# Converting sixteen FFN weight slabs ahead of the first token block, in a postnorm transformer layer with a mixture of experts

## The chip, the cores and the metric

The program runs on the 8 cores of one Trainium2 chip. Each core takes one of eight sequences (4096 tokens of width 1024) with its own copy of all the work, and no core talks to another. The metric is the device time of the slowest core, in microseconds (us).

## The reference, cut to what matters

```
# per sequence, x is [4096, 1024]
h  = layernorm(x) ; spec = h @ W_to.T                  # 1024 -> 512 (real, imag)
scan over time: (sr, si) decayed, rotated, clipped     # 256 complex channels
x2 = x + 0.1 * (spectral_out @ W_from.T)
h  = layernorm(x2) @ W_ffn1.T + b1                     # 1024 -> 4096
h  = gelu(h) @ W_ffn2 + b2                             # 4096 -> 1024
x  = layernorm(x + x2 + 0.1 * h)
# experts, all 8 computed for each token, weighted by a top-2 router
out = sum_e w[e] * ((silu(x @ gate_e.T) * (x @ up_e.T)) @ down_e.T)
x  = layernorm(x + out)
```

All weights arrive as float32; the kernel multiplies them as bf16.

## The kernel before

**Tiling.** Activations lie transposed, channels on the 128 partitions, tokens along the row. The 4096 tokens of a core are taken in 8 blocks of T = 512 (`i` or `j`, 0 to 7). A block goes through: its chain (LN1, the product with W_to, the scan, the product with W_from, giving X2), then LN3, then FFN1 (8 slabs of weights, L629), FFN2 (8 slabs, L662), a layernorm, the router, and the 8 experts (4 slabs gate/up and 2 slabs down each, L774 and L814). The chain of block i+1 is cut into steps that are slipped between the expert slabs of block i; the chain of block 0 has nothing beside it and stands ahead of everything.

**Weights.** A slab is 128 partitions x 4096 bf16, 1 MB, and one slab feeds 32 matmuls of 128x512. There are 16 slabs for the FFN and 48 for the experts. They pass through RING, four slots of 1 MB. The first time a slab is wanted it is only there as float32, and `prepass_unit` makes it: a first slot takes half of the float32 matrix by 4 DMAs and a second slot the other half by 4 more (L257), VectorE casts the first half (L288) and ScalarE the second (L286) into a third slot, and that slot is written to a bf16 scratch tensor in HBM (L292). The third slot is also what the matmuls read. In later blocks `emit_slab_load` finds the key in `scr_ready` and reads the bf16 slab back with one DMA of 1 MB (L369):

```
if key not in scr_ready:
    srcs, dram = _scr_srcs(key)
    ms_cs, mw, jo, oslot = prepass_unit(srcs, dst_dram=dram)
    scr_ready[key] = mw
    ring_free[jo] = [mw]
    return jo, oslot, ms_cs
```

**Order.** There is no scheduler. Each engine runs its instructions in the order in which the Python code appends them (`q[eng]`), with waits on semaphores between them. SP issues every DMA of this story, and so also works in one row: the 8 reads of a unit, then a wait for both casts, then the write, then the reads of the next unit. Each engine's row is blocked by whatever its first instruction waits for.

**What is ahead of block 0's chain.** VectorE builds the cosine and sine tables (L232 to L246), then casts its halves of W_to and W_from (L271, L269). ScalarE casts the other halves (L267), and then runs ahead: the bf16 copies and the squares of LN1 of block 0 (L499, L508), whose sums TensorE makes with a matrix of ones (L505, L513). VectorE takes up LN1 at L521 and needs the sum of squares at L524. LN3 before the first FFN has the same form at L389, L394, L397, L402, L410, and its last instruction for each of 8 chunks is L449.

Of the kernel before, what the change touches and what calls it, by code (L numbers as in the profile page):

```python
# [29 lines left out]
def build(stop_stage="full"):  # L30
# [34 lines left out]
    with es:  # L65
# [51 lines left out]
        def w(eng, ms):  # L117
            if ms is None:
                return
            if isinstance(ms, list):  # L120
                for m in ms:
                    w(eng, m)
                return
            sk, v = ms
            q[eng].append(lambda E, s=sems[sk], vv=v: E.wait_ge(s, vv))
# [8 lines left out]
        def opi(eng, sk, fn):  # L134
            cnt[sk] += STEP[sk]
            v = cnt[sk]
            q[eng].append(lambda E, fn=fn, s=sems[sk], st=STEP[sk]: fn(E).then_inc(s, st))
            if eng in DRAIN_ENGS:
                q[eng].append(lambda E: E.drain())  # L139
            return (sk, v)  # L140
# [10 lines left out]
        def xc(buf, k, width=T):  # L151
            return buf[:, k * width:(k + 1) * width]
# [5 lines left out]
        def ring_slot():  # L158
            j = ring_idx[0] % NRS
            ring_idx[0] += 1  # L160
            ms = ring_free[j]
            ring_free[j] = None
            return j, RING[:, j * 4096:(j + 1) * 4096], ms

        def ring_set_free(j, ms):
            if isinstance(ring_free[j], list):
                ring_free[j] = ring_free[j] + [ms]
            else:
                ring_free[j] = ms

        def slot_dma(j, fn):
            return opd("sync", "R%d" % j, fn)
# [75 lines left out]
        def prepass_unit(srcs, dst_sb=None, dst_dram=None, scale=None, ncols=2048):  # L248
            halves = []
            for hv in range(len(srcs)):  # L250
                jj, slot, msf = ring_slot()
                w("sync", msf)
                g = srcs[hv].shape[0]
                gc_ = ncols // g
                ms_rd = None
                for gg in range(g):
                    ms_rd = slot_dma(jj, lambda E, d=slot.bitcast(F32)[:, gg * gc_:(gg + 1) * gc_], s=srcs[hv][gg]: E.dma_start(out=d, in_=s))  # L257
                halves.append((jj, slot, ms_rd))
            CENG = (("vector", "V"), ("scalar", "S"))
            if dst_sb is not None:  # L260
                ms_cs = []
                for hv, (jj, slot, ms_rd) in enumerate(halves):
                    eng, sk = CENG[hv % 2]
                    w(eng, ms_rd)
                    dstap = dst_sb[:, hv * ncols:(hv + 1) * ncols]
                    if eng == "scalar":
                        ms_c = opi(eng, sk, lambda E, d=dstap, s=slot.bitcast(F32)[:, 0:ncols], sc=(scale or 1.0): E.activation(out=d, in_=s, func=AF.Copy, scale=sc))  # L267
                    elif scale is None:
                        ms_c = opi(eng, sk, lambda E, d=dstap, s=slot.bitcast(F32)[:, 0:ncols]: E.tensor_copy(out=d, in_=s))  # L269
                    else:  # L270
                        ms_c = opi(eng, sk, lambda E, d=dstap, s=slot.bitcast(F32)[:, 0:ncols], sc=scale: E.tensor_scalar(out=d, in0=s, scalar1=sc, scalar2=None, op0=OP.mult))  # L271
                    ring_set_free(jj, ms_c)
                    ms_cs.append(ms_c)
                return ms_cs, None
            jo, oslot, msfo = ring_slot()
            ms_cs = []
            for hv, (jj, slot, ms_rd) in enumerate(halves):
                eng, sk = CENG[hv % 2]
                w(eng, ms_rd)
                if hv == 0:  # L280
                    w(eng, msfo)
                else:
                    w(eng, msfo)
                dstap = oslot[:, hv * ncols:(hv + 1) * ncols]
                if eng == "scalar":
                    ms_c = opi(eng, sk, lambda E, d=dstap, s=slot.bitcast(F32)[:, 0:ncols]: E.activation(out=d, in_=s, func=AF.Copy))  # L286
                else:
                    ms_c = opi(eng, sk, lambda E, d=dstap, s=slot.bitcast(F32)[:, 0:ncols]: E.tensor_copy(out=d, in_=s))  # L288
                ring_set_free(jj, ms_c)
                ms_cs.append(ms_c)  # L290
            w("sync", ms_cs)
            ms_wr = slot_dma(jo, lambda E, d=dst_dram, s=oslot[:]: E.dma_start(out=d, in_=s))  # L292
            return ms_cs, ms_wr, jo, oslot
# [13 lines left out]
        def emit_xload(i, extra=None):  # L307
# [9 lines left out]
        ms_wto, _ = prepass_unit(  # L317
            [wtoR[0:4], wtoR[4:8]],
            dst_sb=WTO[:], scale=0.1)
        ms_wfr, _ = prepass_unit(  # L320
            [wfromR[0:2], wfromR[2:4]],
            dst_sb=WFR[:])
# [9 lines left out]
        scr_ready = {}  # L332

        def _scr_srcs(key):
            if key[0] == "w1":
                fr = key[1]
                return ([w1R[0:4, :, fr * 512:(fr + 1) * 512],
                         w1R[4:8, :, fr * 512:(fr + 1) * 512]],
                        scr_w1[fr])
            if key[0] == "w2":  # L340
                fr, kr = key[1] // 4, key[1] % 4
                return ([w2R[kr * 8:kr * 8 + 4, :, fr * 512:(fr + 1) * 512],
                         w2R[kr * 8 + 4:kr * 8 + 8, :, fr * 512:(fr + 1) * 512]],
                        scr_w2[key[1]])
            if key[0] == "gu":
                _, e, fr = key
                return ([guR[e, 0:4, :, fr * 512:(fr + 1) * 512],
                         guR[e, 4:8, :, fr * 512:(fr + 1) * 512]],
                        scr_gu[e, fr])
            _, e, fr = key  # L350
            return ([dpR[e, 0:4, :, fr * 512:(fr + 1) * 512],
                     dpR[e, 4:8, :, fr * 512:(fr + 1) * 512]],
                    scr_dp[e, fr])
# [326 lines left out]
        prev_out_so = [None]  # L680
        pending_p2 = [None]

        for s in make_chain(0):
            s()

        for i in range(NT):
            t0 = i * T
            x2_last = st["x2_7"]
            ms_ln3, _, _, ln3_bf, _ = emit_ln(lambda k: xc(X2, k), i % 2, gv=G3V, bv=B3V, src_ready=x2_last)
# [168 lines left out]
def _get_nc(stop_stage):  # L858
    if stop_stage not in _CACHE:
        _CACHE[stop_stage] = build(stop_stage)  # L860
    return _CACHE[stop_stage]
# [37 lines left out]
```

How the kernel before makes its waits and increments, by code:

```python
        def w(eng, ms):  # L117
            if ms is None:
                return
            if isinstance(ms, list):
                for m in ms:
                    w(eng, m)
                return
            sk, v = ms
            q[eng].append(lambda E, s=sems[sk], vv=v: E.wait_ge(s, vv))
# [8 lines left out]
        def opi(eng, sk, fn):  # L134
            cnt[sk] += STEP[sk]
            v = cnt[sk]
            q[eng].append(lambda E, fn=fn, s=sems[sk], st=STEP[sk]: fn(E).then_inc(s, st))
            if eng in DRAIN_ENGS:
                q[eng].append(lambda E: E.drain())
            return (sk, v)
# [1 line left out]
        def opd(eng, sk, fn):  # L142
            cnt[sk] += STEP[sk]
            v = cnt[sk]
            q[eng].append(lambda E, fn=fn, s=sems[sk], st=STEP[sk]: fn(E).then_inc(s, st))
            return (sk, v)
```

## Time and profile before

| | |
|---|---|
| time of the kernel, median of 3 runs | 5533.13 us (5530.28 to 5536.56) |
| the profiled execution, its own time | 5537.49 us |
| its span, core 0, the slowest | 5535.9 us |
| spans of the other seven cores | 5500.3 to 5523.5 us |
| TensorE busy | 4155.7 us, 75% of the span |
| VectorE busy | 1982.0 us, 36% |
| ScalarE busy | 1046.7 us, 19% |
| mean granted TensorE clock, core 0 | 0.872 |
| HBM read / written | 625.09 MB / 83.89 MB |

The span is the time from the first to the last instruction of a core. The granted clock is given as a share of full speed: 0.50 is 1.2 GHz and 1.00 is 2.4 GHz, and what lies between is a mean over a stretch that holds both. Busy shares are averages over stages that are limited by different things, so the rows below are taken from single stretches of time.

### The profile page before, as it was taken

What the parts mean: (1) busy time and instruction counts of PE and PEld (TensorE: products, weight loads), DVE (VectorE), ACT (ScalarE), POOL (GpSimd) and SP (SyncE); (2) the same over time, 40 slices, a digit from 0 to 9 for tenths busy, and PEclk for the clock granted to TensorE, in tenths of its full rate; (3) what the DMA queues carried; (4) which work ended last, traced back from release to release, by engine and by line L of the source; (5) the groups of instructions that cost most, each with busy time, mean ns of one, the idle gap of its engine ahead of it and who ended that gap; (6) DMA issues with size and microseconds to landing.
All of it is one profiled execution on the core that took longest, in us unless ns stands there. A gap on an engine that the chain in (4) does not pass through costs nothing.

```text
span 5535.9 us, 55479 instructions; the slowest of 8 cores (5500.3 to 5535.9 us)
## 1 busy us (share of the span) xinstructions
PE 4155.7 (75%) x17472; PEld 1770.7 (32%) x17824; DVE 1982.0 (36%) x2879; ACT 1046.7 (19%) x1559; POOL 467.6 (8%) x391
## 2 busy tenths in 40 slices
PE   1475556666899678976899578976899578976897
PEld 0122222222334233432344233432344233432343
DVE  4313432232443235332443235332443235332333
ACT  1223112231211221121211221121201221121111
POOL 0001000000201010100201010100211010100210
PEclk7687778778999789988999789988899789988898
DMA  2275666634233233314234223324233233323332
GB/s 62 99 243 175 187 191 237 236 121 152 103 126 137 84 114 113 139 69 152 99 123 144 84 107 114 137 76 152 99 122 142 80 114 114 132 81 137 114 144 92
DMA packets 178010, 712.62 MB, mean 129 GB/s; under 512 B 28609, under 2 KB 28737, under 8 KB 112194
## 3 DMA queue, kind: packets, MB, share of 16 engines
q1 hardware_dynamic: 168770, 708.95, 36.3%
q8 instruction: 156, 2.56, 0.2%
q10 hardware_dynamic: 8960, 0.10, 0.1%
q14 instruction: 124, 1.02, 0.1%
HBM read 625.09 MB, written 83.89 MB: 128 GB/s over the span
## 4 chain that ended last, share of the span: by engine, by line
PE 61%; DVE 17%; DMA 6%; ACT 5%; SPq 5%; issue 4%; DVEq 1%; ACTq 1%; POOL 0%; POOLq 0%
PE PB L774 27%; PE PB L814 14%; PE PB L629 8%; PE PB L662 7%; SPq L257 4%; DMA RING<-guT 3%; ACT RING L286 2%; DVE ZS L442 2%; DVE PB L415 1%; DMA RING<-dpT 1%; DVE UPE L787 1%; PE PB L394 1%; PE PB L602 1%; DVE PRD L793 1%; DVEq L139 1%
## 5 line engine op out<-in xcount | busy, mean ns | idle before, releaser
L774 PE MATMUL PB<-BFIN,RING 128*128 128x512 bf16 x8024 | 1870.0, 392 | 192.0 <-ACT RING L286 119.7
L774 PEld LDWEIGHTS PB<-BFIN,RING 128*128 128x128 bf16 x8192 | 815.9, 101 | 1227.4 <-issue 336.9
L814 PE MATMUL PB<-PRD,RING 128*128 128x512 bf16 x4016 | 962.6, 399 | 242.3 <-DVE PRD L793 140.2
L629 PE MATMUL PB<-BFIN,RING 128*128 128x512 bf16 x2000 | 510.9, 414 | 420.0 <-DMA RING<-scr_w 216.2
L787 DVE TENSOR_TENSOR UPE<-PB,CBE 128x512 f32<-128x512 f32 x512 | 354.2, 692 | 1038.6 <-PE PB L774 1008.8
L814 PEld LDWEIGHTS PB<-PRD,RING 128*128 128x128 bf16 x4096 | 411.6, 102 | 788.0 <-issue 363.4
L820 DVE TENSOR_TENSOR ACC<-PB,ACC 128x512 f32<-128x512 f32 x512 | 354.1, 692 | 698.1 <-PE PB L814 666.7
L793 POOL TENSOR_TENSOR PRD<-SG,UPE 128x512 bf16<-128x512 bf16 x256 | 297.4, 1162 | 2907.7 <-DVE UPE L787 2833.1
L781 ACT ACTIVATE SG<-PB 128x512 bf16<-128x512 f32 x512 | 303.7, 598 | 1026.6 <-PE PB L774 1019.4
L662 PE MATMUL PB<-G,RING 128*128 128x512 bf16 x2008 | 466.7, 388 | 24.2 <-ACT RING L286 10.9
L629 PEld LDWEIGHTS PB<-BFIN,RING 128*128 128x128 bf16 x2048 | 212.0, 104 | 717.7 <-issue 516.1
L662 PEld LDWEIGHTS PB<-G,RING 128*128 128x128 bf16 x2048 | 198.1, 99 | 275.7 <-issue 58.8
L672 DVE SCALAR_TENSOR_TENSOR X<-PB,X 128x512 f32<-128x512 f32 x64 | 44.3, 692 | 649.0 <-PE PB L662 649.0
L759 ACT ACTIVATE CBE<-PB 128x512 f32<-128x512 f32 x64 | 38.2, 597 | 1141.6 <-PE PB L756 1141.6
L431 POOL TENSOR_TENSOR ACC<-X,MEANT 128x512 f32<-128x512 f32 x64 | 83.0, 1297 | 2008.3 <-DVE BFIN L423 2008.3
L635 ACT ACTIVATE G<-PB,BHV 128x512 bf16<-128x512 f32 x256 | 175.8, 687 | 276.9 <-PE PB L629 276.7
L793 DVE TENSOR_TENSOR PRD<-SG,UPE 128x512 bf16<-128x512 bf16 x256 | 187.5, 732 | 61.9 <-DVE UPE L787 61.3
L286 ACT ACTIVATE RING<-RING 128x2048 bf16<-128x2048 f32 x64 | 122.2, 1909 | 398.6 <-DMA RING<-dpT 171.7
L288 DVE CAST RING<-RING 128x2048 bf16<-128x2048 f32 x64 | 80.0, 1251 | 290.4 <-DMA RING<-guT 121.0
L389 ACT ACTIVATE BFIN<-X 128x512 bf16<-128x512 f32 x128 | 74.0, 623 | 445.2 <-DVE X L675 393.3
L707 PE MATMUL PB<-RT,BFIN 128*128 128x8 bf16 x256 | 15.8, 167 | 155.5 <-DVE BFIN L423 155.5
L407 DVE TENSOR_SCALAR MEANT<-PB 128x512 f32<-128x512 f32 x24 | 16.6, 691 | 310.2 <-PE PB L394 310.2
(120 smaller groups left out, 1878.1 us busy)
## 6 DMA issues: line engine op xcount, KB each, us to landing
RING<-scr_gu SPq DMA_DIRECT2D x224, 1024.0 KB, 4.8
RING<-scr_w SPq DMA_DIRECT2D x112, 1024.0 KB, 4.8
RING<-scr_dp SPq DMA_DIRECT2D x112, 1024.0 KB, 4.8
RING<-guT SPq DMA_DIRECT2D x256, 256.0 KB, 5.8
scr_gu<-RING SPq DMA_DIRECT2D x32, 1024.0 KB, 5.0
RING<-dpT SPq DMA_DIRECT2D x128, 256.0 KB, 5.4
X<-xT SPq DMA_DIRECT2D x64, 256.0 KB, 4.5
RING<-w1T SPq DMA_DIRECT2D x64, 256.0 KB, 5.4
```

The costliest lines, as they stand in the source:

```text
L257: ms_rd = slot_dma(jj, lambda E, d=slot.bitcast(F32)[:, gg * gc_:(gg + 1) * gc_], s=srcs[hv][gg]: E.dma_start(out=d, in_=s))
L286: ms_c = opi(eng, sk, lambda E, d=dstap, s=slot.bitcast(F32)[:, 0:ncols]: E.activation(out=d, in_=s, func=AF.Copy))
L442: opi("vector", "V", lambda E, k=k: E.tensor_tensor(out=ZS[:, 0:T], in0=src(k), in1=MEANT[:], op=OP.subtract))
L629: mmm = opi("tensor", "T", lambda E, k=k, fc4=fc4, b=b, slot=slot: E.matmul(PB[b][:], slot[:, k * 512 + fc4 * 128: k * 512 + (fc4 + 1) * 1 ...
L635: g_ms[fc] = opi("scalar", "S", lambda E, b=b, fc=fc: E.activation(out=xc(G, fc), in_=PB[b][:], func=AF.Gelu, bias=BHV[:, fc:fc + 1]))
L662: mm_last = opi("tensor", "T", lambda E, jx=jx, kr=kr, oc4=oc4, b=b, slot=slot: E.matmul(PB[b][:], slot[:, jx * 512 + oc4 * 128: jx * 512 ...
L774: mmm = opi("tensor", "T", lambda E, k=k, fc4=fc4, b=b, slot=slot, BFIN=BFIN: E.matmul(PB[b][:], slot[:, k * 512 + fc4 * 128: k * 512 + (f ...
L781: sg_ms[gc] = opi("scalar", "S", lambda E, b=b, gc=gc: E.activation(out=xc(SG, gc), in_=PB[b][:], func=AF.Silu))
L787: ms_up = opi("vector", "V", lambda E, b=b, par=par: E.tensor_tensor(out=xc(UPE, par), in0=PB[b][:], in1=CBE[:], op=OP.mult))
L793: prev_upe[par] = opi(peng, psem, lambda E, uc=uc, par=par: E.tensor_tensor(out=xc(PRD, uc), in0=xc(SG, uc), in1=xc(UPE, par), op=OP.mult))
L814: mmm = opi("tensor", "T", lambda E, k=k, oc4=oc4, b=b, slot=slot: E.matmul(PB[b][:], slot[:, k * 512 + oc4 * 128: k * 512 + (oc4 + 1) * 1 ...
L820: acc_ms[oc] = opi("vector", "V", lambda E, oc=oc, b=b: E.tensor_tensor(out=xc(ACC, oc), in0=PB[b][:], in1=xc(ACC, oc), op=OP.add))
```

## The change

Right before the chain of block 0 is emitted, a loop now runs `prepass_unit` for all 8 slabs of FFN1 and all 8 of FFN2, and enters them in `scr_ready`. Nothing else is edited.

```
+        def prewarm(key):
+            if key in scr_ready:
+                return
+            srcs, dram = _scr_srcs(key)
+            _, mw, jo, _ = prepass_unit(srcs, dst_dram=dram)
+            scr_ready[key] = mw
+            ring_set_free(jo, mw)
+
+        for _fr in range(8):
+            prewarm(("w1", _fr))
+        for _sl in range(8):
+            prewarm(("w2", _sl))
 
         for s in make_chain(0):
             s()
```

In the changed file, lines behind the edit have numbers higher by 13; those named here lie ahead of it, save L659 and above.

The order in which ScalarE meets its work, from its casts of the small matrices to the end of the first FFN. Before:

```order
L267 ACTIVATE WFR<-RING 128x2048
L499 ACTIVATE BFIN<-X 128x512 x8
L508 ACTIVATE BFIN<-X 128x512 x8
L527 ACTIVATE PB<-PB 128x512
L549 ACTIVATE ZS<-PB 128x512
L565 ACTIVATE ZS<-PB 128x512
L389 ACTIVATE BFIN<-X 128x512 x8
L397 ACTIVATE BFIN<-X 128x512 x8
L413 ACTIVATE PB<-PB 128x512
L286 ACTIVATE RING<-RING 128x2048
L635 ACTIVATE G<-PB,BHV 128x512 x4
L286 ACTIVATE RING<-RING 128x2048
```

And ScalarE now (L286 is a cast of half a slab, L499 and L508 are LN1, L389 and L397 are LN3, L635 is the gelu):

```order
L267 ACTIVATE WFR<-RING 128x2048
L286 ACTIVATE RING<-RING 128x2048 x16
L499 ACTIVATE BFIN<-X 128x512 x8
L508 ACTIVATE BFIN<-X 128x512 x8
L527 ACTIVATE PB<-PB 128x512
L549 ACTIVATE ZS<-PB 128x512
L565 ACTIVATE ZS<-PB 128x512
L389 ACTIVATE BFIN<-X 128x512 x8
L397 ACTIVATE BFIN<-X 128x512 x8
L413 ACTIVATE PB<-PB 128x512
L635 ACTIVATE G<-PB,BHV 128x512 x32
```

All 16 casts now stand ahead of L499 instead of one ahead of each four gelus and 8 behind them.

VectorE, as a difference: ahead of LN1 of block 0, and at the end of LN3.

```order
 L271 TENSOR_SCALAR WTO<-RING 128x2048
 L269 CAST WFR<-RING 128x2048
+L288 CAST RING<-RING 128x2048 x16
 L521 TENSOR_SCALAR MEANT<-PB 128x512
 L522 TENSOR_TENSOR ZS<-MEANT 128x512
...
 L448 TENSOR_TENSOR ZS<-ZS,PB 128x512
 L449 TENSOR_SCALAR BFIN<-ZS,G3V,B3V 128x512
-L288 CAST RING<-RING 128x2048 x12
```

The first of VectorE's casts stood behind the last instruction of LN3; all now stand ahead of L521.

SP's row from the end of the conversions to the experts, now (before, the L369 row was not there):

```order
L257 DMA RING<-w2T 128x512 x8
L292 DMA scr_w<-RING 128x4096
L369 DMA RING<-scr_w 128x4096 x16
L312 DMA X<-xT 128x512 x8
L257 DMA RING<-guT 128x512 x8
```

SP's issues of the 16 units keep their order; 16 reads of converted slabs are new behind them.

## Rows read from the trace of the kernel before

**Rows 1.** Busy time of each engine in three stretches of core 0.

```profile
core 0: us, PE busy (x) PEld busy (x) DVE busy (x) ACT busy (x) POOL busy (x), PEclk, DMA share, GB/s
92.00:219.00 127.00, 36.48 (x79) 9.56 (x80) 72.16 (x101) 13.98 (x22) 0.23 (x1) 0.54 0.06 17
219.00:427.00 208.00, 146.65 (x509) 56.50 (x520) 28.09 (x29) 55.15 (x54) 0.00 (x0) 0.81 0.67 232
...
1296.00:1355.00 59.00, 58.74 (x262) 25.24 (x265) 9.55 (x14) 4.47 (x7) 0.00 (x0) 1.00 0.24 89
```

**Rows 2.** What SP's queue waited for until 500 us: total, times, longest.

```profile
SPq L125 <- DVE RING L288: 224.2, 19, 122.8
SPq L125 <- DVE WTO L271: 70.9, 1, 70.9
```

**Rows 3.** SP's queue in order of time: reads and writes of conversion units.

```profile
start us, us, engine line op out<-in xcount [idle before <-releaser]
...
92.24 3.70 SPq L257 DMA_DIRECT2D RING<-w1T  x8
218.85 0.33 SPq L292 DMA_DIRECT2D scr_w<-RING  x1
...
377.90 0.33 SPq L292 DMA_DIRECT2D scr_w<-RING  x1
...
392.19 0.33 SPq L292 DMA_DIRECT2D scr_w<-RING  x1
...
417.38 0.33 SPq L292 DMA_DIRECT2D scr_w<-RING  x1
```

**Rows 4.** One conversion unit of FFN1 in order of time, with its matmuls.

```profile
233.58 5.25 SPq L257 DMA_DIRECT2D RING<-w1T  x8
...
241.72 1.23 DVE L288 CAST RING<-RING 128x2048 bf16<-128x2048 f32 x1 [11.98 <-DMA RING<-w1T]
...
244.34 1.91 ACT L286 ACTIVATE RING<-RING 128x2048 bf16<-128x2048 f32 x1 [1.12 <-DMA RING<-w1T]
...
246.50 8.75 PE L629 MATMUL PB<-BFIN,RING 128*128 128x512 bf16 x32 [4.07 <-ACT RING L286]
```

**Rows 5.** LN1 and LN3 of block 0 in order of time.

```profile
40.28 4.25 ACT L499 ACTIVATE BFIN<-X 128x512 bf16<-128x512 f32 x8
...
88.58 1.23 DVE L269 CAST WFR<-RING 128x2048 bf16<-128x2048 f32 x1 [0.16 <-issue]
...
91.61 0.70 DVE L524 SCALAR_TENSOR_TENSOR PB<-PB,ZS 128x512 f32<-128x512 f32 x1 [0.17 <-issue]
...
183.05 4.26 ACT L389 ACTIVATE BFIN<-X 128x512 bf16<-128x512 f32 x8 [51.87 <-DVE X L606]
...
193.98 0.70 DVE L410 SCALAR_TENSOR_TENSOR PB<-PB,ZS 128x512 f32<-128x512 f32 x1 [1.37 <-PE PB L402]
...
216.71 0.55 DVE L449 TENSOR_SCALAR BFIN<-ZS,G3V,B3V 128x512 bf16<-128x512 f32 x1
```

**Rows 6.** TensorE: the last FFN2 slab of block 0, then FFN rows of block 1.

```profile
418.30 8.75 PE L662 MATMUL PB<-G,RING 128*128 128x512 bf16 x31 [2.65 <-ACT BFIN L389]
...
1196.49 1.87 PE L629 MATMUL PB<-BFIN,RING 128*128 128x512 bf16 x4 [1.62 <-DVE BFIN L449]
1198.57 25.95 PE L629 MATMUL PB<-BFIN,RING 128*128 128x512 bf16 x114 [0.22 <-issue]
...
1296.58 0.39 PE L659 MATMUL PB<-ONER,B2R 1*128 1x512 bf16 x1
...
1325.90 0.39 PE L659 MATMUL PB<-ONER,B2R 1*128 1x512 bf16 x1
```

**Rows 7.** DMA busy tenths from 88 to 110 us, 40 slices of 0.55 us.

```profile
DMA  0011111112578999989798972000000000000000
```

**Rows 8.** Busy time of FFN stretches of blocks 3 and 7, as Rows 1.

```profile
2416.00:2600.00 184.00, 126.02 (x520) 52.59 (x529) 45.09 (x60) 43.38 (x66) 0.00 (x0) 0.82 0.23 86
...
4920.00:5110.00 190.00, 130.23 (x539) 54.47 (x550) 49.26 (x66) 45.50 (x70) 0.00 (x0) 0.82 0.27 100
```

## The prediction, made before the changed kernel was run

> **What bounds the kernel now.** The change touches only the first block, so the first 430 us were cut into stretches [rows 1]. From 92 to 219 us DMA is busy 6% of the time and TensorE 36 of 127 us, at a granted clock of 0.54: the stretch belongs to one dependent chain, LN1, the scan and LN3, mostly on VectorE. From 219 to 427 us, the first FFN, TensorE is busy 147 of 208 us and DMA 67%. So what sets the pace there? I read SP's queue next: its long waits are for VectorE, 224.2 us for its slab casts in 19 waits, of which one of 122.8 us, and 70.9 us for the cast of W_to [rows 2]. In order of time [rows 3] SP issues the reads of the first slab at 92.24 us and then stands until 218.85 us, since VectorE's cast of that slab lies behind LN3. From there a write is issued each 13.24 us: (417.38 - 218.85) / 15. One unit shows why [rows 4]: reads issued from 233.58 us on, the last bytes there for ScalarE's cast at 244.34 us, the cast 1.91 us, and only then matmuls (246.50 us), which take 8.75 us. The next unit's reads stand behind that cast in SP's row. So the conversion is a serial loop of 13.24 us, and the matmuls of a slab fit into it with over 4 us to spare. Conversion bounds the first FFN, and nothing runs beside the chain ahead of it.
>
> **The change, part by part.**
>
> *The moved conversions.* SP's row up to the last write is as before, so the first reads go out at 92.24 us again. DMA is busy until slice 25 of 0.55 us from 88 us [rows 7], that is to about 101.7 us (the tiny router reads are mixed in at its start). Nothing stands ahead of the casts now: VectorE finished L269 at 88.58 + 1.23 = 89.8 us [rows 5]. ScalarE's half ends at about 101.7 + 1.9 = 103.6 us. Then 15 more units follow. The loop is the same: a unit's reads wait for the casts of the one before, its ring slots for a write issued a whole period earlier. I take 13.24 us, since matmuls never stood in that loop: 103.6 + 15 x 13.24 = 302.2 us. No cover lies over it: VectorE and ScalarE run in order, and LN1 stands behind the 16 casts on both.
> The bounds of a period: from above 14.29 us, the longest gap (377.90 to 392.19 us) [rows 3]. From below, the first unit, read with no write beside it: 101.7 - 92.2 = 9.5 us [rows 7], 1.9 us for the cast [rows 4] and 0.4 us with the issue of the write, 0.33 us [rows 3]: 11.8 us. I stay at 13.24, the mean of 15 gaps. That gives -22 to +16 us for 15 of them.
> The Trainium skill (HBM Reference, Specifications) gives a core about 358 GB/s when both cores of a pair stream. A unit moves 3.15 MB, so an estimate from that page is 8.8 us of transfer, with cast and issue 11.1 us a unit, and by it the sum would be 32 us lower. The trace does not agree: the loop has run at 13.24 us.
>
> *LN1's sums lose their cover.* Before, ScalarE did L499 at 40.28 us, while VectorE built tables, and VectorE went from its casts into L521 and L524 (91.61 us) without waiting [rows 5]. Now L499 begins when ScalarE's sixteenth cast ends, at 302.2 us. How long it is from there to L524 can be read off LN3, which has the same instructions: L389 at 183.05 us, L410 at 193.98 us, so 10.9 us [rows 5]. L524 then starts at 313.1 us instead of 91.61: the chain is 221.5 us late. A gain here is excluded, as the order is fixed.
>
> *The chain to the FFN* is untouched: L524 at 91.61 us, the last L449 ending at 216.71 + 0.55 = 217.3 us [rows 5]. What SP does beside it (four of the new reads of 1 MB) meets an idle DMA.
>
> *The first FFN becomes like the later ones.* In the time of the old run (I leave the 221.5 us out), TensorE waits for L449, not for VectorE's slab cast behind it, and takes up its eighth matmul at 217.4 us. Block 1 shows the rest: from its first matmul after the last L449, at 1196.49 us, to the end of the fourth slab, 1198.57 + 25.95, are 28.0 us, with the start at the lower clock in them [rows 6]. Half of FFN2, 132 matmuls, takes 1325.90 - 1296.58 = 29.3 us at clock 1.00 [rows 1, 6]; slabs 5 to 8 of FFN1 are 128, so 28.4 us (in block 0 no output layernorm interrupts them), and FFN2 is 58.6. The new reads hide: 1 MB for each 7.1 us of matmuls is less than the 232 GB/s that DMA moves in the conversions [rows 1], and four slots are loaded ahead. End: 217.4 + 28.0 + 28.4 + 58.6 = 332.4 us. Before it was 418.30 + 8.75 = 427.05 us [rows 6]. Saved: 94.6 us.
> At what clock? In the converting stretch the granted clock is 0.81, a mean between 1.2 and 2.4 GHz, with a gap of over 4 us ahead of each slab [rows 1, 4]; in block 1, without gaps, 1.00. The Trainium skill (TensorE: Matmul & The Clock Gate, "HAM oscillation") holds that waits between bursts throw the clock back to the lower level and that dense work is at the full one. By that rule the saving is the 94.6 us; were the clock to stay at 0.81 after all, it would be 63 us, worked out below as a rival.
>
> *The rest.* From the layernorm behind FFN2 on, every row keeps its order and its slots of the ring (16 more turns, a multiple of four). I count nothing. The 16 reads add 16.8 MB to 709 MB, in stretches where DMA is idle.
>
> *Sum.* +221.5 - 94.6 = +126.9 us. The profiled run took 5537.5 us, 1.6 us outside its span and 4.4 us above the median of 5533.1 us. So 5664 us for such a run and 5660 us for the median, 2.3% longer. Put simply: 16 x 13.24 us of loop, which used to run beside matmuls, now run beside nothing, and what the matmuls get back is only the difference between the loop and themselves.
>
> **The rivals.**
>
> *A. Conversions run faster without compute beside them.* For it: both engines are free, ScalarE has no gelus between its casts. Against it: ScalarE's casts waited for the reads, not for gelus [rows 4]. At the floor of 11.8 us the sum falls by 22 us: about 5638 us.
>
> *B. The FFN does not reach full clock.* Then its matmuls take what they take now, 146.7 us of busy time [rows 1], and end at 217.4 + 146.7 = 364 us, which saves 63 us: 5692 us. Against it: block 1 at 1.00 [rows 1].
>
> *C. Not slower: the later blocks get the time back through the clock.* If 220 us of nearly idle TensorE at the start bought a higher granted clock later, the 5109 us behind 427 us would have to shrink by 127 us, 18 us in each of seven blocks; from that point on the change is no loss: 5533 us. Against it: the FFN stretches of block 3 and block 7 have the same clock, 0.82, though 2500 us of work lie between [rows 8]. The clock follows what is going on around it and keeps no account.
>
> *D. The change doesn't do what it says*, and the slabs are converted again in the FFN: 5755 us. Excluded by the order, where no L286 stands between the gelus and 16 L369 stand on SP.
>
> **How the numbers follow.** The forecast has 0.82; its own range is 5642 to 5680 us (a period between 12.2 and 14.3 us, 2 us either way for the FFN). A has 0.09 and B 0.06; C, with 5533 us, has 0.02, and 0.01 is left for a new wait that nobody sees. The range for 8 in 10 reaches to the edge of A and B: 5632 to 5690 us. What a measurement here can tell from no change is 0.2%, 11 us. Slower by more: 0.98. The 0.02 of C is halved between same and faster.
>
> **What would show it.** In the changed kernel's SP row: writes each 13.2 us from 104 us on, the last near 302 us. L499 on ScalarE near 302 us and L524 near 313 us. TensorE's first L629 near 423 us, and the end of FFN2 near 554 us, with a clock near 0.95 and no wait for casts between slabs. The experts' first conversion 127 us later than before, and the same length from there to the end. I am wrong if the period ahead of the chain is far from 13.2 us, if something of the chain runs between the casts, or if the time behind 554 us differs from the old 5109 us.

## The result, and the profile after

The changed kernel took 5664.35 us as the median of 10 runs (5654.24 at the lowest), the kernel before beside it 5550.95 us. The ratio is 1.0217, with a 95% interval of 1.019 to 1.0245: slower by 2.2%, and clear of no change. Forecast were 5660 us and 2.3%.

In some executions of either kernel the cores of one half of the chip, or of both, show a lower granted clock and take longer: these count in the two medians but not in the ratios, and of a profile of one only the other cores are read. The rows below are of the changed kernel profiled once more, on core 0 as in the rows of before (span 5666.3 us). L629, L659 and L662 lie ahead of the edit and keep their numbers; only lines from L682 on move by 13. The windows view, three stretches, columns as in rows 1:

```profile
core 0: us, PE busy (x) PEld busy (x) DVE busy (x) ACT busy (x) POOL busy (x), PEclk, DMA share, GB/s
92.00:298.00 206.00, 0.00 (x0) 0.00 (x0) 19.63 (x16) 30.23 (x16) 0.23 (x1) 1.00 0.70 239
298.00:433.00 135.00, 43.97 (x103) 12.08 (x106) 72.72 (x102) 20.90 (x38) 0.00 (x0) 0.59 0.11 39
433.00:550.00 117.00, 114.02 (x508) 49.97 (x517) 11.07 (x16) 28.86 (x43) 0.00 (x0) 0.99 0.31 108
```

There are now three stretches in a row where there were two [rows 1]. For 206 us the 16 conversions run and TensorE does nothing, VectorE 20 us, ScalarE 30. Then comes the chain, as long as before. Then an FFN of 117 us in place of 208, at clock 0.99 in place of 0.81. SP's queue in order of time, answering to rows 3:

```profile
92.71 4.51 SPq L257 DMA_DIRECT2D RING<-w1T  x8
105.59 0.33 SPq L292 DMA_DIRECT2D scr_w<-RING  x1
...
298.38 0.33 SPq L292 DMA_DIRECT2D scr_w<-RING  x1
298.81 218.78 SPq L369 DMA_DIRECT2D RING<-scr_w  x16
```

(298.38 - 105.59) / 15 is 12.85 us a unit on this core, 13.13 as the mean over the eight cores (13.30 in the kernel before); single cores lie between 12.7 and 14.2 us. The casts of one such unit, answering to rows 4:

```profile
179.08 1.23 DVE L288 CAST RING<-RING 128x2048 bf16<-128x2048 f32 x1 [11.16 <-DMA RING<-w1T]
181.73 1.91 ACT L286 ACTIVATE RING<-RING 128x2048 bf16<-128x2048 f32 x1 [10.50 <-DMA RING<-w1T]
```

Both engines wait 10.5 us or more for each half slab. For VectorE that is nearly what it was (11.16 us, 11.98 before [rows 4]): the wait did not go when the matmuls went. ScalarE did its gelus in that time before, and waited only 1.12 us after them; its cast was set off by the reads then too. What follows the last cast, answering to rows 5, and TensorE in the FFN, answering to rows 6:

```profile
298.22 4.25 ACT L499 ACTIVATE BFIN<-X 128x512 bf16<-128x512 f32 x8
...
308.19 0.70 DVE L524 SCALAR_TENSOR_TENSOR PB<-PB,ZS 128x512 f32<-128x512 f32 x1 [0.53 <-PE PB L513]
```

```profile
432.48 55.40 PE L629 MATMUL PB<-BFIN,RING 128*128 128x512 bf16 x244 [1.62 <-DVE BFIN L449]
487.81 0.38 PE L659 MATMUL PB<-ONER,B2R 1*128 1x512 bf16 x1
...
517.13 0.39 PE L659 MATMUL PB<-ONER,B2R 1*128 1x512 bf16 x1
...
548.97 1.89 PE L394 MATMUL PB<-BFIN,ONESB 128*128 128x512 bf16 x8 [2.45 <-ACT BFIN L389]
```

All 8 slabs of FFN1 are one run of matmuls without a wait, and half of FFN2 is 29.3 us again. The last row is the layernorm behind the first FFN. I use its start as the mark for every experiment, since everything behind it is untouched: the mean over the cores is 428.2 us in the kernel before and 553.2 us here, 125.0 us later. Each mark is from one profile. How far they repeat, the changed kernel's two profiles show on cores 4 to 7, which both spared: 557.6 and 557.4 us.

### The profile page after: what moved, and what is told of

It reads as the page before. It is cut to its first block, busy times and chain, and to the rows that moved or that the text cites. A ratio compares the mean times of both kernels' runs of the same rounds, so it can differ in the third digit from the quotient of the medians.

```text
span 6222.1 us, 55479 instructions; the slowest of 8 cores (5626.3 to 6222.1 us)
## 1 busy us (share of the span) xinstructions
PE 4743.2 (76%) x17472; PEld 1908.3 (31%) x17824; DVE 1975.2 (32%) x2879; ACT 1046.9 (17%) x1559; POOL 466.9 (8%) x391
## 4 chain that ended last, share of the span: by engine, by line
PE 69%; DVE 13%; DMA 5%; SPq 4%; ACT 4%; issue 3%; DVEq 1%; ACTq 1%; POOL 0%; POOLq 0%
PE PB L787 31%; PE PB L827 16%; PE PB L629 8%; PE PB L662 8%; SPq L257 3%; DMA RING<-guT 2%; ACT RING L286 2%; DVE ZS L442 1%; DVE PB L415 1%; PE PB L394 1%; DVE UPE L800 1%; PE PB L602 1%; DVE PRD L806 1%; PE PB L402 1%; DMA RING<-scr_w 1%
## 5 line engine op out<-in xcount | busy, mean ns | idle before, releaser
L787 PE MATMUL PB<-BFIN,RING 128*128 128x512 bf16 x8024 | 2167.8, 438 | 170.3 <-ACT RING L286 105.5
L787 PEld LDWEIGHTS PB<-BFIN,RING 128*128 128x128 bf16 x8192 | 885.8, 109 | 1430.2 <-issue 1306.6
L827 PE MATMUL PB<-PRD,RING 128*128 128x512 bf16 x4016 | 1131.2, 450 | 212.2 <-DVE PRD L806 122.3
L629 PE MATMUL PB<-BFIN,RING 128*128 128x512 bf16 x2000 | 552.5, 439 | 398.3 <-DMA RING<-scr_w 228.6
L827 PEld LDWEIGHTS PB<-PRD,RING 128*128 128x128 bf16 x4096 | 450.9, 111 | 887.7 <-issue 827.9
L662 PE MATMUL PB<-G,RING 128*128 128x512 bf16 x2008 | 521.8, 422 | 3.2
L629 PEld LDWEIGHTS PB<-BFIN,RING 128*128 128x128 bf16 x2048 | 221.7, 109 | 726.9 <-issue 671.4
L662 PEld LDWEIGHTS PB<-G,RING 128*128 128x128 bf16 x2048 | 211.0, 106 | 294.8 <-issue 238.2
L505 PE MATMUL PB<-BFIN,ONESB 128*128 128x512 bf16 x64 | 18.7, 446 | 303.1 <-ACT BFIN L499 303.1
L635 ACT ACTIVATE G<-PB,BHV 128x512 bf16<-128x512 f32 x256 | 175.8, 687 | 311.4 <-PE PB L629 311.0
L286 ACT ACTIVATE RING<-RING 128x2048 bf16<-128x2048 f32 x64 | 122.2, 1909 | 518.3 <-DMA RING<-dpT 168.4
L389 ACT ACTIVATE BFIN<-X 128x512 bf16<-128x512 f32 x128 | 74.3, 623 | 566.8 <-DVE X L675 515.1
```

The source lines that it names most:

```text
L629: mmm = opi("tensor", "T", lambda E, k=k, fc4=fc4, b=b, slot=slot: E.matmul(PB[b][:], slot[:, k * 512 + fc4 * 128: k * 512 + (fc4 + 1) * 1 ...
L635: g_ms[fc] = opi("scalar", "S", lambda E, b=b, fc=fc: E.activation(out=xc(G, fc), in_=PB[b][:], func=AF.Gelu, bias=BHV[:, fc:fc + 1]))
L662: mm_last = opi("tensor", "T", lambda E, jx=jx, kr=kr, oc4=oc4, b=b, slot=slot: E.matmul(PB[b][:], slot[:, jx * 512 + oc4 * 128: jx * 512 ...
L787: mmm = opi("tensor", "T", lambda E, k=k, fc4=fc4, b=b, slot=slot, BFIN=BFIN: E.matmul(PB[b][:], slot[:, k * 512 + fc4 * 128: k * 512 + (f ...
L827: mmm = opi("tensor", "T", lambda E, k=k, oc4=oc4, b=b, slot=slot: E.matmul(PB[b][:], slot[:, k * 512 + oc4 * 128: k * 512 + (oc4 + 1) * 1 ...
```

## The experiments

All marks below are means over the eight cores of one profile, unless a core is named.

**The changed kernel again**, no edit.

> The changed kernel once more, for a profile with all cores at one level of clock. Theory (serial loop in the open, LN1's sums behind it, FFN at full clock): writes of converted slabs each 13.1 to 13.3 us from 104 us on, the last near 302 us; L524 of block 0 near 313 us on core 0; end of FFN2 near 554 us; 2.2 to 2.4% over the kernel before. Rival A (faster conversions without compute): a period under 12.5 us, last write before 292 us. Rival B (FFN not at full clock): end of FFN2 near 585 us.

Measured: the rows above. Core 0: last write at 298.4 us, L524 at 308.2, mark at 549.0; by mean L524 at 311.6 us against 90.9 before, 220.7 us later (221.5 forecast). The period is above the 12.5 us of A and the FFN ends far ahead of the 585 us of B: neither.

**Converted twice**: the cost without the gain.

```
             _, mw, jo, _ = prepass_unit(srcs, dst_dram=dram)
-            scr_ready[key] = mw
             ring_set_free(jo, mw)
```

> The changed kernel, but the 16 slabs are not entered in scr_ready, so block 0's FFN converts them a second time as in the kernel before. It shows the cost alone. Theory (cost +221, gain -95, and the gain comes from the FFN having its slabs ready): first FFN again 208 us long, time 221 us over the kernel before (4.0%). Rival (part of the gain came from elsewhere, as a better clock in later blocks, rival C): under 210 us over it, and a mean clock behind the first FFN above that of the kernel before.

Measured: the mark is at 649.2 us, 221.0 us behind the kernel before. The FFN on core 0:

```profile
429.00:642.00 213.00, 144.70 (x508) 56.13 (x520) 30.25 (x32) 55.24 (x54) 0.00 (x0) 0.80 0.67 227
```

It is the row of before again (clock 0.81, DMA 0.67, 146.65 us of matmuls): from LN3's sums to the mark are 240.6 us as a mean, 242.6 before. Behind the mark it takes 5088.1 us, the kernel before 5085.8. So the cost is 221 us and the gain is what this kernel lacks against the changed one, 649.2 - 553.2 = 96 us (2 of them stand ahead of LN3's sums, in a slightly longer period), and rival C falls: 220 idle microseconds on TensorE bought nothing later.

**LN1's sums ahead of the conversions.**

```
+        chain0 = make_chain(0)
+        chain0[0]()
         for _fr in range(8):
             prewarm(("w1", _fr))
...
-        for s in make_chain(0):
+        for s in chain0[1:]:
```

> The changed kernel, but the first step of block 0's chain (L499, L508 and their matmuls) stands ahead of the 16 conversions. It prices the term for LN1's sums. Theory (the sums lost their cover): L499 runs at 40 us again, L521 follows VectorE's last cast at once, and the time is 12 to 13 us under the changed kernel: 10.9 us for the sums, and about 3 us because the chain then starts from VectorE's last cast, which ends before ScalarE's, less 1.6 us for L521 and L522. Rival (the sums hide beside something in the changed kernel): no difference, within 3 us.

Measured on core 0, timeline:

```profile
293.90 1.23 DVE L288 CAST RING<-RING 128x2048 bf16<-128x2048 f32 x1 [11.38 <-DMA RING<-w2T]
295.29 0.69 DVE L521 TENSOR_SCALAR MEANT<-PB 128x512 f32<-128x512 f32 x1 [0.16 <-issue]
...
296.93 0.70 DVE L524 SCALAR_TENSOR_TENSOR PB<-PB,ZS 128x512 f32<-128x512 f32 x1 [0.17 <-issue]
...
298.49 0.33 SPq L292 DMA_DIRECT2D scr_w<-RING  x1
```

L524 now starts 1.56 us ahead of the last write, where it was 9.81 us behind it: 11.4 us. The mark is 13.9 us earlier (539.3 against 553.2), of which 2.0 us are a shorter period (13.00 against 13.13, which is scatter); 12 us remain, as expected. They are the 10.0 us of LN1's sums and, on core 0, 1.4 us because the chain now starts from VectorE's last cast and not from ScalarE's. The term for LN1 is real.

**No writes in the early units** (reads and casts alone, then converted again in the FFN).

```
+            if not write:
+                return ms_cs, None, jo, oslot
...
-            _, mw, jo, _ = prepass_unit(srcs, dst_dram=dram)
+            cs, _, jo, _ = prepass_unit(srcs, dst_dram=dram, write=False)
```

> As the kernel that converts twice, but the 16 early units are not written to HBM (reads and casts only). It prices the write in the period. Theory (the next unit's 2 MB reads share the DMA with the write's 1 MB, so the write is in the period): 11.0 to 12 us a unit instead of 13, the layernorm behind the first FFN (L394) at 625 to 635 us instead of 650 us on average over the cores. Rival (issue and landing time of 8 reads set the period, the write is free): within 0.3 us of 13.1.

Measured in one run: the mark is at 630.2 us, as the theory had it, and the mean of L524 is 293.6 us against 313.7 in the kernel that converts twice, 20.1 us over 15 periods: 1.34 us a unit, so 11.95 in place of 13.29. The 1 MB written costs only a tenth of a period, though it is a third of the bytes. On core 0, ScalarE's row:

```profile
248.22 1.91 ACT L289 ACTIVATE RING<-RING 128x2048 bf16<-128x2048 f32 x1 [9.69 <-DMA RING<-w2T]
259.22 1.91 ACT L289 ACTIVATE RING<-RING 128x2048 bf16<-128x2048 f32 x1 [9.10 <-DMA RING<-w2T]
```

With nothing beside them, 2 MB of reads still keep ScalarE waiting for 9 us, and then DMA waits for ScalarE. Most of the period is this alternation. The floor of 11.8 us that I had taken from the first unit was a good one for a unit without a write; with the write the loop took 13.0 to 13.3 us.

**The conversions pipelined, in the same place.** The reads of unit n+2 go out when the casts of unit n end, while those of n+1 are on their way.

```
+        pw_read(0)
+        pw_read(1)
+        for n in range(16):
+            pw_cast(n, BOTH)
+            pw_write(n)
+            if n + 2 < 16:
+                pw_read(n + 2)
```

> The 16 conversions in the same place ahead of block 0's chain, but the reads of unit n+1 go out before the casts of unit n: float32 halves go through four slots in G, which lies idle there, and bf16 results through two in ACC. Bytes and casts are the same. Theory (the 13.2 us are a serial chain: transfer, cast, issue): the period falls to the transfer alone, 9 to 10.5 us, and the time by 15 x 3 to 4, 40 to 60 us under the changed kernel, still 1.2 to 1.6% over the kernel before. Rival 1 (the page's share of 358 GB/s holds for this stream): 8.8 us a period, 66 us under. Rival 2 (3.15 MB need 13 us here whatever the order): no difference.

Measured: the mark at 502.6 us, 50.6 us ahead of the changed kernel, and 9.7 us a unit on core 0 (9.6 as the mean), as the theory had it. L524 is still 170.1 us later than in the kernel before. ScalarE's first and last cast of a slab on core 0, and the window over all of them:

```profile
104.28 1.91 ACT L720 ACTIVATE ACC<-G 128x2048 bf16<-128x2048 f32 x1 [64.40 <-DMA G<-w1T]
...
249.93 1.91 ACT L720 ACTIVATE ACC<-G 128x2048 bf16<-128x2048 f32 x1 [8.03 <-DMA G<-w2T]
```

```profile
92.00:252.00 160.00, 0.00 (x0) 0.00 (x0) 19.63 (x16) 30.70 (x17) 0.23 (x1) 1.00 0.95 308
```

DMA is busy 95% in place of 70%, and a unit of 3.15 MB goes at 324 GB/s. The Trainium skill (HBM Reference, Specifications) gives about 358 GB/s to a core of a streaming pair, an estimate of 8.8 us. Here the rate comes within a tenth of that, once two units are in flight; in the kernel's own serial loop a unit took 13.1 us.

**Only FFN1's slabs ahead.**

```
-        for _sl in range(8):
-            prewarm(("w2", _sl))
```

> The changed kernel with only the 8 slabs of FFN1 converted ahead; those of FFN2 are converted where they are used, as in the kernel before. Theory: the chain is late by 103.6 + 7 x 13.1 + 10.9 - 91.6 = 115 us; FFN1 runs in 56 us, FFN2's conversions start inside it as slots of the ring come free and then set the pace at 13.2 us, so the first FFN with its chain ends 57 us earlier relative to the chain; L394 comes 58 us later than in the kernel before, near 486 us. Rival (the gain is per slab, 95/16 us each, and so is the whole): +127/2 + 5 = 69 us, near 497 us.

Measured on cores 4 to 7: their mark is at 497.6 us against 431.3 before, +66.3 us: the rival's +69 is nearer than my +58. SP's queue on core 6 shows the larger part of the miss:

```profile
192.29 163.98 SPq L369 DMA_DIRECT2D RING<-scr_w  x8
362.85 8.66 SPq L257 DMA_DIRECT2D RING<-w2T  x8
386.15 0.33 SPq L292 DMA_DIRECT2D scr_w<-RING  x1
```

The first conversion for FFN2 begins at 362.85 us, when the slots of the ring come free, but its second cast stands behind the gelus on ScalarE (384.18 us), and the write is at 386.15, after FFN1's last matmul. I had it done inside FFN1. From there the period is 13.1 us. The chain's part held within 3 us (LN3's sums 118 us later than before, 115 expected); from LN3's sums to the mark 51.5 us were saved, 57 expected.

**The conversions beside the chain.** As the pipelined kernel, but ScalarE casts both halves, in the gaps of its own row, and SP starts reading at 15 to 18 us. The router's weights, which SP read ahead of the conversions, now load behind the chain.

```
+        # how many units are cast ahead of each step of the chain
+        PLAN = {0: 2, 1: 6, 5: 8, 8: 10, 11: 14}
+        for si, s in enumerate(make_chain(0)):
+            if si in PLAN:
+                pw_go(PLAN[si])
+            s()
```

> The 16 conversions stand beside block 0's chain and the table building, not ahead of them: both halves are cast by ScalarE in its gaps, VectorE casts none, float32 halves go through G and bf16 results through ACC, and SP issues the first reads right behind the small matrices (about 18 us) without waiting for VectorE. Theory (the cost is only that the conversions lie in the open; the gain in the FFN is real): the chain reaches L449 at 217 us as in the kernel before, the FFN takes 115 us behind it, and the layernorm after it (L394) comes 90 to 95 us earlier than in the kernel before, about 335 us; time 1.6 to 1.7% under it, about 5440 us. Rival (ScalarE's casts or the DMA stream delay the chain, whose own operations stand in the same row): L394 later than 350 us, the gain under 80 us. Rival C (the clock of later blocks depends on the start): the stretch behind L394 longer than 5075 to 5106 us by more than 20 us.

Measured: ratio 0.9833 (0.98 to 0.9867), 1.7% faster than the kernel before; the mark at 345.6 us, 82.6 us earlier than before, 207.6 us earlier than in the changed kernel. That is 10 us short of the 335 us of the theory and ahead of the 350 us of the first rival. Behind the mark it takes 5090.8 us, within the 5075 to 5106 us of the single cores before, so rival C is not seen. On core 0, the stretch of the conversions and the FFN:

```profile
18.00:192.00 174.00, 34.55 (x75) 9.04 (x76) 86.41 (x221) 71.20 (x58) 0.00 (x0) 0.68 0.90 289
...
228.00:341.00 113.00, 112.02 (x503) 49.41 (x513) 9.97 (x15) 27.01 (x40) 0.00 (x0) 1.00 0.34 123
```

The FFN has its full gain (145.1 us from LN3's sums to the mark, 146.4 in the changed kernel, 242.6 before) and the conversions cost 15 us instead of 221: LN3's sums come at 200.5 us, 185.6 before. L524 is already 13.5 us late, and ScalarE's queue shows 12 of them:

```profile
13.67 28.01 ACTq L204 DMA_DIRECT2D LDV<-ldec  x1
...
44.96 1.28 ACT L209 ACT_TABLE_LOAD   x1 [44.96 <-DMA FRV<-freq]
```

The last of the small loads lands at 45 us on this core in place of 33, beside the stream of weights, and the tables wait for it.

**The same, with the small loads reordered.**

```
+        for dst, src in ((LDV[:], ...), (FRV[:], ...)):
+            ms_sf = opd("scalar", "SF", ...)     # first; the other six behind the seeds
-        w("scalar", ms_sl)
+        w("scalar", ms_sf)
```

The router's weights load early again, into UPE, and the casts stand elsewhere in the chain: `PLAN = {1: 3, 5: 5, 8: 7, 11: 12}`.

> As the kernel with the conversions beside the chain, with two of its own delays taken out: the two small loads on which the tables wait (log_decay, frequencies) go first on ScalarE's queue with a semaphore of their own, the six others behind the four table seeds; and the router's weights load early into a part of UPE, so that SP's last conversions don't stand behind them. Theory (the start of the chain was set by the landing of those loads, 33 us in the kernel before and 47 us with the conversions beside it, and the rest of the chain by VectorE in a row): tables start near 7 us, L524 comes 25 to 31 us earlier than 91.6 us, the first FFN 25 to 31 us earlier and at full pace; L394 behind the first FFN near 305 us, 2.1 to 2.3% under the kernel before, 5410 to 5420 us. Rival (the six other loads, slowed by the conversion stream, hold LN1 up through ScalarE, which issues them, or through LN1's gains): L524 not before 80 us, and 1.7 to 1.9% under.

Measured: ratio 0.9808 (0.9726 to 0.989), the lowest of all; 2.1 to 2.3% were forecast, and the interval doesn't part it from the kernel above (0.9833). The marks do, by 18.9 us. L524 comes at 64.7 us on core 0 and LN3's sums 25 us earlier than before, as the theory had it, but the mark is at 326.7 us and not at 305. SP's queue and TensorE on core 0:

```profile
185.52 11.39 SPq L732 DMA_DIRECT2D scr_w<-ACC  x2
197.05 95.01 SPq L374 DMA_DIRECT2D RING<-scr_w  x16
...
204.26 1.44 PE L638 MATMUL PB<-BFIN,RING 128*128 128x512 bf16 x3 [39.69 <-DMA RING<-scr_w]
205.91 56.38 PE L638 MATMUL PB<-BFIN,RING 128*128 128x512 bf16 x247 [0.22 <-issue]
```

The chain now ends before the stream does: the first read of a finished slab (197.05 us) stands behind the last write in SP's row, and TensorE's wait ends with it. Not all of its 39.7 us are lost, since LN3's own work lies in them: from LN3's sums to the mark are 166.5 us against 146.4 in the changed kernel, so about 20 us are. The bound has moved from the chain to the 16 units at about 10 us each. Three things changed at once here; what the new places of the casts and the router's load are worth was not tried alone.

## Why the prediction was right

*The period.* Forecast 13.24 us, measured 13.13 (mean of cores). The reason given, that matmuls never stood in the loop, is shown: without them the casts still wait for their reads, and only opening the loop (9.7 us) or taking the write out (11.95 us) moved the period. Over all profiles with these 16 conversions ahead the mean is 13.00 to 13.29 us, so rival A has nothing left that stands out of the scatter.

*The late chain.* 221.5 us forecast, 220.7 measured at L524; converting twice shows the cost alone, 221.0 us. Of this, LN1's sums were put at 10.9 us; from ScalarE's last cast to L524 are 10.0 us on core 0, and moving them back ahead gave 12 us. That the sum fits to a microsecond is partly luck. The forecast was made from core 0's rows, and the mean of the cores hit it; on core 0 itself L524 came 216.6 us later, since its period fell from 13.24 to 12.85 us (6 us over 15 units), its first unit ended 2 us later than I had it, and LN1's sums took 1 us less. Its mark came 119.5 us later, not 126.9.

*The FFN.* 94.6 us forecast, 96.2 measured from LN3's sums to the mark (242.6 against 146.4), and 94.2 against the kernel that converts twice (240.6), which differs in nothing but that its slabs are not ready. Its clock of 0.99 settles B. The Trainium skill (TensorE: Matmul & The Clock Gate, "HAM oscillation") has waits between bursts throw the clock back, and both rows agree: 0.81 with a wait ahead of each slab and 0.99 without.

*The rest.* Behind the mark the kernel before takes 5085.8 us, the converting-twice kernel 5088.1, the changed one 5086 to 5093 on cores 4 to 7 of the profile above; its cores 0 to 3 took 5117 to 5124, with clocks of 0.880 to 0.883 against 0.888. These 30 us are not the change's: in its fastest counted run, 5654.24 us, the eight spans have a mean of 5634 us, and the mean span before plus 125.0 us at the mark is 5639 us. The sum of the parts is +125.0 us at the mark, +126.9 forecast; the ratio of whole runs, 2.2%, is 120 us with an interval of 105 to 136.

*Where a step of the same kind failed.* For half the change I was 8 us short, 3 in the chain and 5 to 6 in the FFN, where I had put the first conversion of FFN2 too early, for want of two queues: ring slots in SP's row and the gelus in ScalarE's. In the full change no such conversion is left.

## What to carry to other kernels

Work that is moved ahead of a chain is paid in full when its engines run in order, even if they idle through most of it: 50 us of casts and 70% of DMA time made a stretch of 206 us. What matters is beside what it runs. The same 16 conversions cost 221 us ahead of the chain as they were, 170 us there with two units in flight, and 15 us beside it; the FFN got its 96 us in all three.

Before moving a loop, ask what its period consists of. Here it was transfer, then cast, then transfer; the period could be read from the rows of before, and room for a second unit in flight took a quarter off it.

## What the runs showed of the hardware

The granted clock reads 1.00 until TensorE has done its first work, and that reading is no speed. Core 0 from 60 us on, first the changed kernel, where no matmul has run, then the one with LN1's sums ahead, where 16 have run by 51 us:

```profile
60.00:300.00 240.00, 0.00 (x0) 0.00 (x0) 40.56 (x96) 32.23 (x20) 0.23 (x1) 1.00 0.61 207
```

```profile
60.00:290.00 230.00, 0.00 (x0) 0.00 (x0) 39.20 (x94) 28.64 (x15) 0.23 (x1) 0.50 0.61 206
```

Both stretches hold no matmul. The changed kernel's first eight, still under a reading of 1.00, tell more:

```profile
302.61 3.47 PE L505 MATMUL PB<-BFIN,ONESB 128*128 128x512 bf16 x8 [302.61 <-ACT BFIN L499]
```

That is 0.43 us each. In the FFN, at a reading of 0.99, 244 such matmuls take 55.40 us, 0.23 us each: the first eight ran at the lower level. So the mean clock of the changed kernel, 0.883 on core 0 against 0.872 before, is no gain in speed; with LN1's sums ahead it reads 0.868 on the same core, and that kernel is the faster of the two.

A small load can hold a queue for long, and longer beside a stream of large ones: the issue of LDV, 1 KB, held ScalarE's queue for 28 us beside the weight stream and for 15.5 us in the kernel before, behind six other small loads, the last of them the bias (BHV, 16 KB in single elements). At the head of the queue, in the last kernel, the same load's issue took 0.43 us, so the load itself is cheap to issue. Which of the six ahead of it holds the queue was not tried.
